# The -1e30 row of the first half of layer 2 added to the carried exponent by an accumulating GpSimd transfer

**Profiler page.** One profiled execution on the slowest core, in us unless ns is written; L12 is line 12 of the kernel. 1 busy time (PEld: TensorE's weight loads), 2 busy tenths in 40 slices (PEclk: granted clock), 3 DMA queues, 4 the chain that ended last, 5 costly groups with the idle time before them and its releaser, 6 DMA issues. The chain is left out here.

```text
span 4314.8 us, 73174 instructions
## 1 busy us (share of the span) xinstructions
PE 3674.2 (85%) x20115; PEld 2479.4 (57%) x20115; DVE 3556.1 (82%) x5989; ACT 3256.8 (75%) x10836; POOL 2345.5 (54%) x2344
## 2 busy tenths in 40 slices
PE   2999999999996999997899996888867777688786
PEld 2777777777774666664566664454534444355544
DVE  2777777777775788885999995999979999698896
ACT  2999999999996799995899995555546777554454
POOL 3666666666663776662333323444425556177776
PEclk9999999999998999998999998999989999899998
DMA  2455555445454333332333323434333444333332
GB/s 53 122 133 132 131 134 132 130 128 136 130 131 115 96 100 97 95 98 60 88 93 94 93 71 81 108 105 108 106 80 100 118 120 120 84 105 102 96 103 59
DMA packets 690761, 451.60 MB, mean 105 GB/s; under 512 B 138595, under 2 KB 618185, under 8 KB 690624
## 3 DMA queue, kind: packets, MB, share of 16 engines
q1 hardware_dynamic: 504736, 310.80, 27.2%
q0 software_dynamic: 56528, 81.64, 7.6%
q10 hardware_dynamic: 129360, 57.82, 4.8%
HBM read 252.90 MB, written 199.90 MB: 105 GB/s over the span
## 5 line engine op out<-in xcount | busy, mean ns | idle before, releaser
L1121 POOL DMA_INDIRECT slot_src_rows<-x,src_table_cols x392 | 398.5, 1016 | 518.3 <-PE psum L217 276.9
L228 ACT ACTIVATE node_z<-psum 128x128 f32<-128x128 f32 x1960 | 508.8, 287 | 34.0 <-PE psum L208 34.0
L613 ACT ACT_TABLE_LOAD x398 | 510.6, 1283 | 10.5 <-ACT slot_new L1242 1.3
L228 ACT ACTIVATION_READ_ACCUMULATOR node_z<-psum 128x1 f32 x1960 | 430.5, 221 | 0.0
L1121 POOL DMA_INDIRECT slot2a_src_rows<-x,src_table_cols x196 | 232.2, 1185 | 352.9 <-PE psum L217 216.5
L1121 POOL DMA_INDIRECT slot2b_src_rows<-xl,src_table_cols x196 | 278.0, 1418 | 182.6 <-PE psum L217 136.0
L228 ACT ACTIVATE slot_logit<-psum 128x128 f32<-128x128 f32 x980 | 257.9, 282 | 70.2 <-PE psum L208 65.7
L854 DVE TENSOR_TENSOR node_x<-psum,node_rstd 128x512 f32<-128x512 f32 x294 | 200.8, 683 | 112.5 <-POOL node_rstd L949 109.1
L946 POOL TENSOR_TENSOR node_variance<-node_mean_square,eps 128x4 f32<-128x4 f32 x196 | 80.8, 412 | 364.7 <-ACT node_z L228 364.7
L1146 POOL DMA_INDIRECT out_nodes<-slot_new,out_index x196 | 217.5, 1110 | 90.3 <-issue 58.5
L1125 POOL DMA_INDIRECT slot_dst_rows<-in_x,dst_gather_cols x196 | 199.7, 1019 | 111.6 <-PE psum L217 55.3
(11 more groups left out here) (388 smaller groups left out, 12168.8 us busy)
## 6 DMA issues: line engine op xcount, KB each, us to landing
x<-node_x SPq DMA_DIRECT2D x294, 256.0 KB, 3.3
slot_keep<-keep SPq DMA_DIRECT2D x147, 256.0 KB, 4.0
node_xT<-in_x_T SPq DMA_DIRECT2D x98, 256.0 KB, 3.8
out_nodes<-node_x SPq DMA_DIRECT2D x98, 256.0 KB, 2.3
x<-slot_new ACTq DMA_DIRECT2D x98, 256.0 KB, 5.2
slot_dst_rows<-x SPq DMA_DIRECT2D x98, 256.0 KB, 4.3
staged<-node_gathered SPq DMA_DIRECT2D x98, 128.0 KB, 2.7
xl<-node_xl SPq DMA_DIRECT2D x98, 128.0 KB, 3.6
```

What stands on the lines that cost most here:

```text
L228: ins = act.activation(g.z[u][:, t, :], rows[:, t, :], ACT.Square, scale=float(D ** -0.5), accum_out=g.mean_square[u][:, t:t + 1])
L613: act.add_instruction(mybir.InstLoadActFuncSet(name=nc.get_next_instruction_name(), ins=[], outs=[], act_func_set_id=wanted[0]))
L1121: pool.indirect_dma_start(src_rows[u][:, t, 0:src_width], None, table, column(c.src_table_cols[order], u, i, t))\
```

**Old kernel.**

| what | value |
|---|---|
| time, median of 3 runs | 4313.99 us (4309.46 to 4320.74) |
| profiled execution, its own time | 4316.51 us |
| its span | 4314.8 us |
| TensorE (matmul) busy | 3674.2 us, 85% |
| VectorE (DVE) busy | 3556.1 us, 82% |
| ScalarE (ACT) busy | 3256.8 us, 75% |
| GpSimd (POOL) busy | 2345.5 us, 54% |

**Reference program.**

```python
def _gatv2_layer(x, src, dst, Wl, bl, Wr, br, att, bias, heads, out_ch, concat):
    xl = (x @ Wl + bl).reshape(N, heads, out_ch)
    xr = (x @ Wr + br).reshape(N, heads, out_ch)
    e = jax.nn.leaky_relu(xl[src] + xr[dst], NEG_SLOPE)
    logits = jnp.einsum('ehc,hc->eh', e, att)
    m = jax.ops.segment_max(logits, dst, num_segments=N)
    ex = jnp.exp(logits - m[dst])
    denom = jax.ops.segment_sum(ex, dst, num_segments=N)
    alpha = ex / denom[dst]
    msg = xl[src] * alpha[..., None]
    out = jax.ops.segment_sum(msg, dst, num_segments=N)
    ...
h = _gatv2_layer(x, src, dst, Wl1, bl1, Wr1, br1, att1, bias1, heads=8, out_ch=16, concat=True)
h = jax.nn.elu(h)
h = _gatv2_layer(h, src, dst, Wl2, bl2, Wr2, br2, att2, bias2, heads=1, out_ch=64, concat=False)
```

**Patch.**

`neg` is now computed once in the preparation, for both orders, and stored in DRAM beside `keep`. Layers 0, 1, 2b and 3 load it by a transfer of its own, broadcast to the 128 partitions (layer 0 no longer loads `keep`, which it doesn't use). Layer 2a has no `neg` tile: VectorE subtracts the new maximum from the carried one (e_c), a GpSimd-issued transfer adds the row from DRAM onto `expo[:, 1]` (mask), and exp waits for that transfer and for e_p. The ScalarE step neg is gone in all five passes, the VectorE step shift in 2a. PLAN changes for all five: in 0, 2b and 3 only the entry of neg is taken out; 1 and 2a have new numbers.

```diff
@@ -96,28 +96,27 @@
...
-        "1": (19.105, (11.662, 9.583, 9.583, 13.150, 27.501, 13.451, 17.559, 31.611, 21.012, 23.091, 31.611, 36.791,
-        39.923, 40.569, 45.689, 33.558, 37.931, 36.517, 48.277, 48.369, 39.816, 52.632, 54.174,
...
-        "2a": (23.029, (2.884, 13.479, 13.960, 9.209, 2.765, 29.029, 32.701, 28.127, 28.355, 20.682, 20.682, 41.956, 64.353,
-        31.873, 33.520, 35.292, 38.462, 39.160, 54.972, 67.503, 64.353, 50.023, 56.105, 75.199,
-        57.185, 58.089, 60.885, 61.163, 74.740, 87.110, 72.767, 82.368, 76.748, 91.799, 90.703,
-        94.655, 3.342, 3.342, 9.111, 18.999), ()),
...
+        "1": (17.969, (0.917, 0.917, 3.256, 17.156, 7.626, 10.634, 20.484, 9.032, 15.069, 20.484, 27.548, 30.637, 33.159,
+        34.832, 23.722, 29.866, 26.787, 36.241, 36.241, 34.294, 38.979, 42.331, 47.062, 49.587,
...
+        "2a": (47.612, (44.199, 44.199, 10.436, 14.037, 72.909, 74.199, 44.037, 50.405, 38.564, 51.529, 98.475, 139.076,
+        54.632, 67.394, 77.481, 38.901, 97.200, 102.491, 107.890, 153.449, 112.495, 122.050,
+        172.401, 129.964, 131.548, 137.730, 138.147, 146.999, 190.422, 159.061, 169.163, 160.725,
+        206.410, 179.337, 184.564, 74.964, 84.412, 99.881, 101.148), ()),
...
@@ -178,7 +177,7 @@
 
 
 
-UNCOUNTED = ("store", "gather", "put", "dst_gather", "scatter")
+UNCOUNTED = ("store", "gather", "put", "dst_gather", "scatter", "mask")
 
 
 def tiles_of(t):
@@ -379,6 +378,7 @@
     row_prev = [load(f"row_prev{o}", [SLOT_CHUNKS, CHUNK], a["dst_prev_rows"][o], I32, temp) for o in range(2)]
     skip = temp("skip", [P, SLOT_TILES])
     keep = [temp(f"keep_r{o}", [SLOT_CHUNKS, CHUNK]) for o in range(2)]
+    neg = [temp(f"neg_r{o}", [SLOT_CHUNKS, CHUNK]) for o in range(2)]
     S = {n: temp("S_" + n, [P, D]) for n in ("att_src", "att_dst", "a_src", "a_tgt", "a_edge")}
     same_head = {4: temp("same_head4", [P, D]), 8: temp("same_head8", [P, D]), 16: c.S16}
     stats, mean = temp("stats", [P, 7, 6]), temp("mean", [P, 7, 2])
@@ -409,10 +409,11 @@
                 for dst, src in loads:
                     sp.dma_start(dst, src).then_inc(loaded, 16)
 
-            sp.wait_ge(masks, 2)
+            sp.wait_ge(masks, 4)
             for o in range(2):
                 sp.dma_start(dram.keep[o], keep[o][:, :]).then_inc(stored, 16)
-            sp.wait_ge(stored, 32)
+                sp.dma_start(dram.neg[o], neg[o][:, :]).then_inc(stored, 16)
+            sp.wait_ge(stored, 64)
 
         @block.gpsimd
         def _(pool):
@@ -455,6 +456,9 @@
             for o in range(2):
 
                 v.tensor_tensor(keep[o][:, :], row_here[o][:, :], row_prev[o][:, :], ALU.is_equal).then_inc(masks, 1)
+            v.wait_ge(masks, 2)
+            for o in range(2):
+                v.tensor_scalar(neg[o][:, :], keep[o][:, :], BIG, -BIG, ALU.mult, ALU.add).then_inc(masks, 1)
             v.wait_ge(made, 29)
 
             v.tensor_scalar(c.center[:, :], c.ident[:, :], -1.0 / D, None, ALU.add).then_inc(worked, 1)
@@ -548,7 +552,7 @@
             v.wait_ge(worked, n + 3)
 
             v.wait_ge(counted, 3)
-            v.wait_ge(masks, 2)
+            v.wait_ge(masks, 4)
             v.scalar_tensor_tensor(out=first_row[:, :], in0=keep[0][:, :], scalar=1.0, in1=slot_row[:, :], op0=ALU.subtract,
                                    op1=ALU.mult).then_inc(firsts, 1)
             v.wait_ge(firsts, 1)
@@ -974,6 +978,7 @@
 
 
 
+MASKED = ("2a",)
 HEADS = {"0": 16, "1": 4, "2a": 8, "2b": 1, "3": 4}
 ORDER = {"0": 0, "1": 1, "2a": 0, "2b": 1, "3": 0}
 ITER_TILES = PER_ITER // P
@@ -986,7 +991,7 @@
 
 def slot_chain(layer):
 
-    head = [("ACT", "neg"), ("PE", "srcT"), ("PE", "dstT"), ("ACT", "srcT")]
+    head = [("PE", "srcT"), ("PE", "dstT"), ("ACT", "srcT")]
     front = {
         "0": [("ACT", "dstT"), ("PE", "k"), ("PE", "q"), ("ACT", "k"), ("PE", "e0"), ("DVE", "qk"), ("ACT", "e0"),
               ("PE", "e1"), ("DVE", "qke"), ("ACT", "e1"), ("PE", "r"), ("PE", "v")],
@@ -995,7 +1000,10 @@
                ("PE", "r"), ("PE", "v")],
         "2b": [("DVE", "dst"), ("PE", "z"), ("ACT", "z"), ("DVE", "z"), ("PE", "r")],
         "3": [("DVE", "dst"), ("PE", "l"), ("ACT", "l"), ("DVE", "l"), ("PE", "v")]}[layer]
-    softmax = [("DVE", "fc"), ("DVE", "f"), ("DVE", "shift"), ("DVE", "e_p"), ("DVE", "e_c"), ("ACT", "exp")]
+    if layer in MASKED:
+        softmax = [("DVE", "fc"), ("DVE", "f"), ("DVE", "e_c"), ("POOL", "mask"), ("DVE", "e_p"), ("ACT", "exp")]
+    else:
+        softmax = [("DVE", "fc"), ("DVE", "f"), ("DVE", "shift"), ("DVE", "e_p"), ("DVE", "e_c"), ("ACT", "exp")]
     if layer == "0":
         sums = [("DVE", "v"), ("DVE", "den"), ("DVE", "pv"), ("PE", "tot"), ("DVE", "num"), ("DVE", "tot")]
     elif layer == "1":
@@ -1037,7 +1045,8 @@
 
         src_rows = g.many("src_rows", [P, TILES, D])
         dst_rows = g.many("dst_rows", [P, TILES, D])
-        keep, neg = g.many("keep", [P, CHUNK]), g.many("neg", [P, CHUNK])
+        keep = g.many("keep", [P, CHUNK]) if layer != "0" else None
+        neg = g.many("neg", [P, CHUNK]) if layer not in MASKED else None
         xs, xd = g.many("xs", [P, CHUNK]), g.many("xd", [P, CHUNK])
         t1, t2 = g.many("t1", [P, CHUNK]), g.many("t2", [P, CHUNK])
         logit_rows = g.many("logit", [P, TILES, D])
@@ -1056,7 +1065,8 @@
         act_T = t2
         g.z = logit_rows
 
-        src_ready, dst_ready, keep_ready = g.sems("src_ready"), g.sems("dst_ready"), g.sems("keep_ready")
+        src_ready, dst_ready = g.sems("src_ready"), g.sems("dst_ready")
+        keep_ready, neg_ready, masked = g.sems("keep_ready"), g.sems("neg_ready"), g.sems("masked")
         edge_ready, res_ready = g.sems("edge_ready"), g.sems("res_ready")
         stored = g.sems("stored")
         map_ready, cleared = g.sem("map_ready"), g.sem("cleared")
@@ -1084,9 +1094,13 @@
                         continue
                     if not first:
 
-                        sp.wait_ge(*g.DVE.done(u, i - 1, "e_c"))
-                    sp.dma_start(keep[u][:, :], dram.keep_flat[order][ds(start(i, u), CHUNK)].partition_broadcast(P))\
-                      .then_inc(keep_ready[u], 16)
+                        sp.wait_ge(*g.DVE.done(u, i - 1, "e_p" if layer in MASKED else "e_c"))
+                    if layer != "0":
+                        sp.dma_start(keep[u][:, :], dram.keep_flat[order][ds(start(i, u), CHUNK)].partition_broadcast(P))\
+                          .then_inc(keep_ready[u], 16)
+                    if layer not in MASKED:
+                        sp.dma_start(neg[u][:, :], dram.neg_flat[order][ds(start(i, u), CHUNK)].partition_broadcast(P))\
+                          .then_inc(neg_ready[u], 16)
                     if layer == "0":
                         sp.dma_start(src_rows[u][:, :, :], rows_of(dram.staged, start(i, u))).then_inc(src_ready[u], 16)
                     elif layer == "2b":
@@ -1126,7 +1140,7 @@
                     .then_inc(dst_ready[u], 16)
 
             def work(u, i, step):
-                kind, t = step[:-1], int(step[-1])
+                kind, t = ("mask", 0) if step == "mask" else (step[:-1], int(step[-1]))
                 if kind == "gather" and layer == "0":
 
                     gather_source(u, i, t)
@@ -1140,6 +1154,11 @@
                     if t == 0:
                         pool.wait_ge(*g.PE.done(u, i, "dstT"))
                     gather_target(u, i + 1, t)
+                elif step == "mask":
+
+                    pool.wait_ge(*g.DVE.done(u, i, "e_c"))
+                    pool.dma_start(expo[u][:, 1, :], dram.neg_flat[order][start(i, u):start(i, u) + CHUNK].partition_broadcast(P),
+                                   accum_op=ALU.add).then_inc(masked[u], 16)
                 elif kind == "scatter":
                     if t == 0:
                         pool.wait_ge(*g.DVE.done(u, i, "x4"))
@@ -1170,11 +1189,7 @@
 
             def work(u, i, step):
                 tag, _, what = step.partition("_")
-                if step == "neg":
-
-                    act.wait_ge(keep_ready[u], (i + 1) * 16)
-                    act_copy(act, g, u, neg[u][:, :], keep[u][:, :], scale=BIG, bias=-BIG)
-                elif step == "srcT":
+                if step == "srcT":
                     act.wait_ge(*g.PE.done(u, i, "srcT"))
                     if layer == "2b":
                         act_copy(act, g, u, xs[u][:, :], A(u), ACT.Identity, c.value_bias2[:, 0:1])
@@ -1202,7 +1217,11 @@
                     act.wait_ge(*g.PE.done(u, i, "l"))
                     act_copy(act, g, u, t1[u][:, :], A(u), scale=SLOPE)
                 elif step == "exp":
-                    act.wait_ge(*g.DVE.done(u, i, "e_c"))
+                    if layer in MASKED:
+                        act.wait_ge(masked[u], i * 16 + 16)
+                        act.wait_ge(*g.DVE.done(u, i, "e_p"))
+                    else:
+                        act.wait_ge(*g.DVE.done(u, i, "e_c"))
```

(10 more changed lines are left out.)

**Estimate beforehand.** The prediction took ScalarE as the limit in layer 1 and VectorE in layer 2a. Layer 1 gains 27 us, layer 2a stays level, the rest counts nothing: 4314 - 27 = 4287 us, range 4248 to 4370.

**After the run.** New time over old: 1.0267, so slower.

The changed kernel takes 4434.27 us (median of 8 runs, 4428.13 to 4439.37), the kernel before 4319.05 us beside it (8 runs, 4309.46 to 4325.21): a ratio of 1.0267, with a 95% interval of 1.0255 to 1.0279. It is 115 us slower.

A forecast was written before the change was run, and what follows sets the result against it.

The forecast's parts named there:

- the first half of layer 2 level: Layer 2a: the saved VectorE step, 29 us over 49 chunks, is offset by a wait of about 0.6 us per chunk.
- The round trip of the new transfer: Layer 2a, e_c to denominator scan: transfer must land within 4.3 us, estimated 4.9, so VectorE waits about 0.6 us per chunk.
- the 0.9 us that the prediction took off: Layer 2a: some 0.9 us less time for the transfer's landing, because exp2, queued on ScalarE behind the exponential, is needed right after.
- The saved VectorE step: Layer 2a: the sum of carried exponent and row goes, 0.60 us per chunk, 29 us over 49 chunks.
- The strongest way to the other side: Layer 2a: accumulating transfer lands after about 6.4 us, wait 2.1 us per chunk, 74 us more, 4361 us; slower by over 0.3%: 0.31.
- The gain of 27 us in layer 1: Layer 1: ScalarE loses 0.646 us per chunk, 32 us over 49 chunks; VectorE and TensorE let about 27 through.
- layer 0 stayed: Layer 0: TensorE is the limit, so nothing is counted for the lost ScalarE step or the added load.
- the added 256 KB loads of the other passes: Layers 0, 2b and 3: nothing is counted for the added 256 KB loads.

**Why the prediction was wrong.**

The forecast was a gain of 27 us, all of it from layer 1, with the first half of layer 2 level; the measured result is a loss of 115 us (4434.27 against 4319.05 us), all but a few us of it in the first half of layer 2, and layer 1 gained nothing.

**The main cause was not in the sum: a wait for a store's landing.** In the first half of layer 2, TensorE starts a stream's next chunk only when the stores of its previous result (`xl` and `xlr`) have landed, though what it needs is that ScalarE has copied that result out of PSUM. The new 256 KB accumulating transfer is issued 0.64 us ahead of the larger store, `xlr` (the DMA engines are 79% busy from 2905 to 2910 us), and this store lands after 4.6 us instead of 2.3. TensorE starts late, VectorE waits about 3 us for its transposes, and the pass takes 13.41 us per chunk instead of 10.99, 116 us over 48 chunks. By an estimate some 30 us of these came by TensorE's clock, which fell after the longer idle. With this one wait changed to one for ScalarE's copy, the kernel took 4317.7 us, level with the kernel before (ratio 1.0008, 0.9997 to 1.0018). With the transfer left out and the wait kept it took 4301 us (one run). Both are needed, the traffic and the wait. The prediction put both at nothing: it had no term for the wait, and none for what the transfer does to others in flight. The Trainium skill's page "DMA: Bandwidth & Descriptors", in its section "Issuing engines are not separate DMA queues", says that transfers issued from different engines run on the same 16 DMA engines and interleave. The trace agrees: a GpSimd transfer doubled the landing time of a ScalarE store.

**The sign of it stood in the trace of before.** One chunk: the issue of the store, TensorE's transposes of the source and target rows, and VectorE's scan of the latter:

```profile
2907.69 0.39 ACTq L1255 DMA_DIRECT2D xlr<-slot2a_new  x1
...
2910.13 0.63 PE L217 MATMUL psum<-ident,slot2a_src_rows 128*128 128x128 f32 x4 [1.01 <-issue]
2910.59 0.60 PE L217 MATMUL psum<-ident,slot2a_dst_rows 128*128 128x128 f32 x4
2911.80 1.26 DVE L1466 TENSOR_TENSOR_SCAN slot2a_xd<-slot2a_keep,slot2a_xd,psum 128x512 f32<-128x512 f32 x1
```

TensorE already sat idle for 1.0 us per chunk until the store of xlr had landed, 2.3 us after its issue, while VectorE never idled. In this chunk the transposes were done 0.6 us before VectorE came to them: the pass could bear a landing some 0.6 us later, and it came 2.3 us later. The prediction asked how long the new transfer takes and who waits for it; it did not ask whose transfers it would delay.

**The round trip of the new transfer: its length was right, its price was not.** The prediction estimated 4.9 us from the end of VectorE's subtraction (e_c) to landing and a wait of VectorE of 0.6 us per chunk. In one chunk of the run with TensorE's wait moved, ScalarE's exponential starts 4.93 us after the end of e_c, in one of the changed kernel 5.22 us. But the scan that needs it, the one of the denominators, did not wait in either. The term that was mis-sized is the 0.9 us that the prediction took off for the exponential queued behind (exp2): exp2 had to wait for VectorE's own later step anyway, and in the run with TensorE's wait moved the exponential was done 0.64 us before the scan needed it. There the median chunk took 10.88 us, as without any transfer. With the transfer on a spare tile that nobody waits for the time was 4434.34 us, the same as changed.

**The saved VectorE step.** The prediction let the new wait eat all of it. The step is gone, but of its 0.60 us only 0.21 came back in the median chunk, 10.88 us after 11.09, both with TensorE's wait moved and with the transfer left out. The rest went into the new order of work: VectorE now waits for ScalarE's copy of the product z, and the step ahead of that wait takes 1.03 us from its start to the next one's where it took 0.64. That is 0.39 us, and 11.09 - 0.60 + 0.39 gives the 10.88.

**The strongest way to the other side was the right worry with the wrong victim.** It said that accumulating makes the transfer read its destination too, and land after 6.4 us, at the cost of 74 us. The transfer is heavier: the DMA share from 2700 to 3120 us is 0.57 with the wait moved and 0.41 without the transfer, both at 10.88 us per chunk, so by an estimate from these it takes 1.7 us of all 16 engines, and the plain copy 0.9 us (0.43 at 12.54 us per chunk). The same page of the Trainium skill says, under "Rules for kernel authors", that an accumulating DMA reads its destination and writes it later; a factor of two in engine time agrees with that. Yet it landed after 4.7 us, and the loss came by way of another transfer. As a plain copy, at the same place and of the same bytes, it still cost more than half of the loss (4382.5 us, one run), so accumulating was not the heart of it.

**The gain of 27 us in layer 1 did not come.** The prediction took ScalarE, busy for 510.73 of 530 us, for the limit, and counted its lost 0.646 us step nearly in full. Layer 1 took 543.1 us for 48 chunks after 541.6, with 23 us less work on ScalarE. The step had run while ScalarE's queue issued the store of the result, 0.38 us, and the next table load comes behind that issue: with layer 1 in its old order and only this step taken out, the table load began at 2310.28 us as before, and the median chunk took 11.32 us after 11.31. In the new order ScalarE waits 0.75 us per chunk (27.0 us in 36 chunks) for a scale that VectorE makes; why that order ends at the same 11.31 us per chunk was not tested.

**What the prediction had right:** layer 0 stayed (584.4 after 585.7 us), and the added 256 KB loads of the other passes cost nothing that shows. With the first half of layer 2 alone put back to its old order, with the row loaded into a tile and added by VectorE, the kernel took 4313.56 us, a ratio of 1.0007 (0.9996 to 1.0019).

**What to carry to other kernels.**

Before adding a transfer, list the transfers in flight at that moment and who waits for their landing, in the code and not only in the profile: a wait for a store that stands in for a cheaper condition (the copy out of PSUM is done) is harmless until the store is slowed down, and then it sets the period. And a step on a nearly full engine is worth its duration only if something waits right behind it: look at what starts after it and whether that would have started earlier without it.

**What was not expected of the hardware.**

TensorE's clock fell by half after an idle gap, and that added to the loss. Windows of the changed kernel, then of the run without the transfer, over the same times:

```profile
2905.00:2910.00 5.00, 2.33 (x13) 1.25 (x11) 3.69 (x8) 2.60 (x4) 3.88 (x4) 0.95 0.79 164
2910.00:2912.00 2.00, 2.00 (x10) 2.00 (x11) 0.00 (x0) 1.26 (x3) 0.94 (x1) 0.50 0.77 193
```

```profile
2905.00:2910.00 5.00, 4.80 (x22) 2.52 (x21) 4.70 (x8) 2.46 (x7) 3.07 (x2) 1.00 0.37 92
2910.00:2912.00 2.00, 2.00 (x13) 1.37 (x12) 2.00 (x4) 2.00 (x4) 1.52 (x2) 1.00 0.22 58
```

TensorE was idle for 2.67 us until 2909.97. From 2910 to 2912 us the granted clock is 0.50, the lower of its two levels (1.2 GHz), and four transposes took 1.09 us that take 0.63 at the full clock. One chunk later, after 2.32 us idle, the clock stayed at 1.00 (2918 to 2926 us), the transposes took 0.63 us, and the chunk was 1.2 us shorter (12.80 against 14.0 us from dst scan to dst scan). Of the 1.2 us, 0.4 come from the store, after whose issue TensorE started 4.57 and not 4.94 us later; the rest lies between TensorE's start and VectorE's scan. The Trainium skill's page "TensorE: Matmul & The Clock Gate", in "What's actually happening", has the clock gated to 1.2 GHz by lack of activity, and 2.4 GHz given with activity; these windows agree. So a wait on TensorE can cost more than its length. Over 38 chunks in the middle of the pass the way from TensorE's start to VectorE's scan took 1.83 us on the mean; in the two chunks in which it was shortest, the one just named among them, and in the median chunk with the transfer as a plain copy (granted clock 0.98 from 2700 to 3120 us) it took 1.20 us. By an estimate from these the clock cost some 0.6 us per chunk, about 30 us of the 116. The larger part is the landing: from the issue of the store to TensorE's start 4.74 us on the mean, and 2.46 us with the transfer left out.
